# A recommender tower with its tile loops written out on every engine

### Which function is being tuned?

```python
def cin_layer(h, h0, W, b):
    x = einsum('bhd,bmd,ohm->bod', h, h0, W.reshape(128, Hn, 32)) + b
    return relu(x)
x1 = cin_layer(e, e, W1, b1)                 # 128 outputs
direct2 = cin_layer(x1[:, :64], e, W2, b2)   # 128 outputs
z = concat([x1[:, 64:], direct2], axis=1).sum(axis=-1)
h = relu(concat([z, dense], 1) @ W_top1 + b_top1)   # 208 -> 512
h = relu(h @ W_top2 + b_top2)                       # 512 -> 256
y = h @ W_top3                                      # 256 -> 1
```

### What does the change do?

Each hardware loop over tiles, and the loop of GpSimd over the last tile's chunks, becomes a Python loop, which runs while the program is built. Every tile is then in the program as code of its own, and the values in the waits and the offsets are constants. The instructions that compute, and their order on each engine, stay the same; the register arithmetic and the jumps go.

```diff
@@ SyncE
-            with sp.Fori(1, TILES - 1) as t:
+            for t in range(1, TILES - 1):
@@ GpSimd
-            with pool.Fori(1, TILES - 2) as t:
+            for t in range(1, TILES - 2):
...
-            with pool.Fori(CHUNKS - PER_TILE, CHUNKS) as c:
+            for c in range(CHUNKS - PER_TILE, CHUNKS):
                 iteration(c, None, None, now=False)
@@ TensorE
-            with pe.Fori(1, TILES - 1) as t:
+            for t in range(1, TILES - 1):
                 for g in range(PER_TILE):
                     pe_iteration(pe, t * PER_TILE + g, g, t)
@@ ScalarE
-            with act.Fori(1, TILES - 1) as t:
+            for t in range(1, TILES - 1):
@@ VectorE
-            with dve.Fori(1, TILES - 1) as t:
+            for t in range(1, TILES - 1):
```

### Where does the old version spend its time?

One profiled execution on the slowest core, in us unless ns is written; L12 is line 12 of the kernel. 1 busy time (PEld: TensorE's weight loads), 2 busy tenths in 40 slices (PEclk: granted clock), 3 DMA queues, 4 the chain that ended last, 5 costly groups with the idle time before them and its releaser, 6 DMA issues.

```text
span 2282.7 us, 24932 instructions
## 1 busy us (share of the span) xinstructions
PE 2201.3 (96%) x8008; PEld 1360.3 (60%) x8008; DVE 1865.9 (82%) x1820; ACT 1420.2 (62%) x1553; POOL 2035.8 (89%) x796
## 2 busy tenths in 40 slices
PE   0899999999999999999999999999999999999999
PEld 0466666666566665666656665566665666666664
DVE  1788888888888888888888888888888888888882
ACT  1666666666566676666666666666666666665653
POOL 7898999999899998999989999899989988888883
PEclk9999999999999999999999999999999999999999
DMA  3312311122111321122211221112311122111110
GB/s 78 87 60 65 86 56 47 56 76 74 54 52 47 94 66 47 53 71 64 78 47 47 73 77 56 50 56 64 94 48 47 51 76 72 56 42 42 56 42 14
DMA packets 76359, 138.23 MB, mean 61 GB/s; under 512 B 18545, under 2 KB 19185, under 8 KB 73266
## 3 DMA queue, kind: packets, MB, share of 16 engines
q1 hardware_dynamic: 65714, 111.22, 15.4%
q0 software_dynamic: 10496, 25.18, 4.8%
HBM read 11.56 MB, written 0.00 MB: 5 GB/s over the span
## 4 chain that ended last, share of the span: by engine, by line
PE 90%; DVE 4%; issue 3%; POOL 1%; ACT 1%; DMA 0%; DVEq 0%; ACTq 0%
PE misc L363 18%; PE acc L371 15%; PE acc L375 15%; PE acc L372 15%; PE acc L430 14%; PE acc L381 5%; PE ybank L358 5%; PE ybank L339 1%; PE misc L411 1%; POOL emb L258 1%; PE misc L420 1%; PE misc L394 1%; DVE raw L618 1%; DVE whole L564 1%; DVE raw L574 1%
## 5 line engine op out<-in xcount | busy, mean ns | idle before, releaser
L276 POOL TENSOR_TENSOR low<-raw,high 128x1536 fp32r<-128x1536 f32 x512 | 1771.6, 3490 | 140.1 <-ACT high L485 137.6
L485 ACT CAST high<-raw 128x1536 fp32r<-128x1536 f32 x512 | 758.0, 1480 | 149.6 <-DVE raw L618 136.9
L371 PE MATMUL acc<-high,w2h 128*128 128x512 f32 x1536 | 769.4, 501 | 0.0
L618 DVE TENSOR_TENSOR raw<-ybank,xr 128x1536 f32<-128x1536 f32 x384 | 651.3, 1751 | 4.5 <-DMA xr<-xr 0.5
L372 PE MATMUL acc<-high,w2l 128*128 128x512 f32 x1536 | 605.7, 394 | 0.0
L363 PE MATMUL misc<-whole,w1t 128*128 128x512 f32 x1024 | 465.2, 596 | 5.6 <-DVE whole L564 5.6
L375 PE MATMUL acc<-low,w2h 128*128 128x512 f32 x1536 | 440.7, 395 | 0.0
L372 PEld LDWEIGHTS acc<-high,w2l 128*128 128x128 f32 x1536 | 289.4, 188 | 137.9 <-issue 92.1
L371 PEld LDWEIGHTS acc<-high,w2h 128*128 128x128 f32 x1536 | 289.4, 188 | 135.5 <-issue 92.2
L521 ACT ACTIVATE xr<-misc 64x512 f32<-64x512 f32 x256 | 151.6, 592 | 322.0 <-PE misc L363 318.9
L564 DVE TENSOR_TENSOR whole<-ybank,bsb 128x512 f32<-128x512 f32 x512 | 329.9, 686 | 26.9 <-issue 10.2
(11 more groups left out here) (54 smaller groups left out, 1259.1 us busy)
## 6 DMA issues: line engine op xcount, KB each, us to landing
xr<-xr SPq DMA_DIRECT2D x128, 224.0 KB, 2.5
xr<-xr SPq DMA_DIRECT2D x128, 192.0 KB, 2.6
xr<-xr SPq DMA_DIRECT2D x128, 160.0 KB, 2.5
emb<-neg POOLq DMA_DIRECT2D x16, 1024.0 KB, 5.9
xr<-xr SPq DMA_DIRECT2D x128, 96.0 KB, 2.4
xr<-xr SPq DMA_DIRECT2D x128, 64.0 KB, 2.4
emb<-land SPq DMA_DIRECT2D x7, 1024.0 KB, 4.4
xr<-xr SPq DMA_DIRECT2D x128, 32.0 KB, 2.4
```

Source lines behind the costliest of these rows:

```text
L276: nc.gpsimd.tensor_tensor(low[:, k, :, :], raw[:, k, :, :], high[:, k, :, :].bitcast(F32), ALU.subtract)\
L371: nc.tensor.matmul(psum, w2h[:, k * WIDE + a, :], high[:, k, a, :], start=False, stop=False)
L485: nc.scalar.copy(high[:, k, :, :], raw[:, k, :, :]).then_inc(s_high, 1)
L618: nc.vector.tensor_tensor(raw[:, k, :, :], ybank[:, 1:YS, :], thrice(xr[:, parity, k + 1, :]), ALU.mult)\
```

### How long did it take before?

| | |
|---|---|
| time, median of 3 runs | 2285.05 us (2283.84 to 2285.44) |
| the profiled execution | 2284.7 us, span 2282.7 us |
| PE (TensorE matmul) busy | 2201.3 us, 96% of the span |
| DVE (VectorE) busy | 1865.9 us, 82% |
| ACT (ScalarE) busy | 1420.2 us, 62% |
| POOL (GpSimd) busy | 2035.8 us, 89% |
| chain that ended last, on PE | 90% of the span |
| chain, "issue" | 3% of the span |
| instruction queue q8 | 74 packets, 1.21 MB |

### What happened to the run time?

Faster: a run takes 0.84% less time than it did.

The kernel with all tiles written out takes 2265.69 us (2264.62 to 2267.14, 4 runs) against 2285.24 us (2283.84 to 2285.74, 4 runs) of the kernel before beside it: ratio 0.9916, 95% interval 0.9899 to 0.9933.

What follows compares the result with a forecast made beforehand. TensorE, busy 96% of the span, was taken to bound the kernel. Five turns times 3.7 to 3.8 us saved, about 19 us, gave 2266 us; 2260.3 if the entry's loss went too. Predicted 2265 us, range 2258 to 2274.

Steps and rivals of the forecast that it cites:

- the chunk itself would not change: Inside a tile: written-out code runs the chunk at the looped pace, 16.84 against 16.847 us; register arithmetic costs nothing there.
- the loss stood at the turns: At the five jumps back between tiles: 4.7 us lost at the first turn, 24.75 us with entry and exit.
- a rest would stay: At each tile's start: extra reductions on VectorE remain, so a turn shrinks only to the entry's 0.9 us.
- the wait is one for instructions: Around a turn: VectorE's 2.01 us and ScalarE's 2.86 us, released by nothing, are the fetch of the loop's first instructions.
- new code might bring the same waits back: In the written-out tiles: fetching new code could keep some of the turn's wait, or longer streams could starve the engines.
- half the gain, 2275 us: At the turns: some of the wait is the fetch of new code anyway, half stays and 2275 us comes out.
- a slower kernel at 2318 us: Both waits, 4.87 us together, twice in each of six tiles: 58 us against 25 saved; chance of slower 0.03.

### Why was the prediction right?

The main cause of the gain is that a wait of VectorE (2.0 us) and one of ScalarE (2.5 us), at each of five jumps back, have gone: they waited for the first instructions of the loop's body. With the loops kept and the jumps announced by a hint, the kernel took 2269.04 us against 2284.44 before; with loops on VectorE alone it took 2274.79, on ScalarE alone 2274.46, and on TensorE, GpSimd and SyncE together 2265.73. That is no more than with no loop at all: 0.9919 of the kernel before on the same chip, against 0.9916 for the kernel with every tile written out (2265.69 us).

- **That the chunk itself would not change** held. It was read from the step, the time from one chunk to the next: 16.85 us in the first tile, which was written out before too, and in a looped one. The step is 16.85 us after. So the register arithmetic that fell away (2609 instructions fewer on balance) was worth nothing inside a tile: TensorE sets the step there, with the other engines ahead of it.

- **That the loss stood at the turns**, the changes of tile with a jump back, held, in size as well. Forecast were five turns that shrink from about 4.6 us to 0.9, 19 us. Measured were 4.62 to 0.77, 3.85 a turn and 19.4 us in all with the loop's entry. The time forecast was 2265 us and the sum 2266; 2265.69 came out. An agreement that close is in part luck: the kernel before itself had medians of 2285.24 and 2284.44 us on two occasions. The method that gave this: measure the steady step, multiply, and subtract it from the distance over the place of interest. The busy shares (TensorE 96%) would have said that there is little to gain, and the chain's "issue" of 3% of the span holds other places too.

- **That a rest would stay** held. A tile's change costs 0.77 us without any loop. The chain goes there through VectorE's extra reduction, 1.10 us, as the forecast had it; no run left that reduction out. The forecast's 0.9 us was read at the loop's entry and held another 0.1 us: kernels in which VectorE loops lose 0.90 to 0.93 us at the entry, the others 0.77 to 0.79. VectorE then has a register operation of 0.08 us ahead of that reduction in the trace, for the place where it writes. That this operation is the whole of the 0.1 us wasn't tested.

- **That the wait is one for instructions** was argued from waits that nothing released, and the runs show it twice. With each tile loop's jump announced and nothing else changed, the turns cost 0.90 to 0.93 us. And in the kernel before an 8 KB packet on an instruction queue begins inside each of the ten waits, 0.02 to 0.28 us after VectorE's has begun and 0.83 to 0.86 us after ScalarE's; around the same changes of tile that queue moves nothing when the jump is announced or every tile is written out. (The list of waits names TensorE's L375 as what ended ScalarE's; at the first turn L375 was over at 609.27 us, a microsecond before ScalarE went on at 610.29.) The Trainium skill says, on the page "Runtime: NRT & Kernel Launch", section "Instruction fetch mechanics", that a taken branch whose target lies outside the pages held causes a DMA fetch before the engine goes on. The traces agree for VectorE (1.9 to 2.2 us idle in the kernel before) and ScalarE (2.5 us idle ahead of the first rounding). No run here tells why TensorE's jump is free: its trace shows no idle time without a releaser at the turn.

- **That new code might bring the same waits back**, as the forecast allowed (half the gain, 2275 us, or a slower kernel at 2318 us), did not come. The written-out kernel shows no such wait of VectorE or ScalarE at a change of tile: here the code that follows in order came in time.

- **Where the two engines' prices meet.** The waits of VectorE and ScalarE, 2.0 and 2.5 us, could have overlapped, and then one engine written out would have gained nothing. They don't: on the chain before, VectorE's began at 600.17 us and ScalarE's at 607.27, seven us apart at the first turn. Alone they cost 1.87 and 1.77 us a turn, together 3.85.

### What carries over to other kernels?

Measure the steady step of a loop's body and compare it with the distance over the jump back; the difference, less what the first pass has in extra work, is what writing it out can bring. Not every loop pays: here the loops of two engines of five held all of the cost, and looping the other three (2265.73 us) cost nothing. Look for a packet on an instruction queue inside the wait before calling it a fetch. Announcing the jump gave 82% of the gain with the loops kept (15.4 us, where writing out VectorE and ScalarE gave 18.7 on the same chip), so code size need not grow for it.

### What did the runs show of the hardware?

- The kernel with the announced jumps takes 3.3 us more than the written-out one. Its turns and its entry explain about 0.9 (six times 0.15). In its trace 2.5 us more lie at the very end: the output's DMA is issued at 2262.92 and the span ends at 2267.1, 4.2 us later; in the written-out kernel that is 2263.56 and 2265.2, 1.6 us. The time is SyncE's: from the start of its last branch (2264.15) to its next instruction (2266.84) are 2.69 us, against 0.17 in the written-out kernel (2264.81 to 2264.98). An 8 KB packet on instruction queue q14 begins at 2265.08, inside this wait, and the written-out kernel has none in its last 15 us. So it looks like one more wait for instructions; why the hint leaves one there stays open.

- The granted clock scatters at the start. The first group of eight `misc` matmuls, near 57 us, took 5.41 us on the chain before, 6.47 after, and 5.10 to 5.74 in the four others. Stretches of both kernels (columns: us, busy time of each engine, PEclk, DMA share, GB/s), first before, then after:

```profile
50.00:70.00 20.00, 12.92 (x30) 4.74 (x30) 9.10 (x11) 9.68 (x15) 12.95 (x14) 1.00 0.50 129
```

```profile
50.00:70.00 20.00, 14.44 (x28) 5.70 (x29) 7.77 (x10) 8.99 (x15) 11.95 (x13) 0.91 0.41 109
```

The mean granted clock was 0.91 of full speed (2.4 GHz) after and 1.00 before: in the trace after it stood at its lower level, 1.2 GHz, from 66.41 to 69.82 us, and in the one before it first fell at 70.83, TensorE having been busy for 14.4 and 12.9 of these 20 us. The other four kernels, with the same work in this stretch, had 1.00, so the change isn't shown to be the cause. The chain after was 0.26 us behind the one before at the first `misc` group and 1.86 at the third (95.07 against 93.21 us), and it kept that: this is why the profiled spans differ by less than the medians.
